# Attention scores as 64-column matmuls in two column tiles of TensorE, issued in two lumps per slot

**Profile.** One profiled execution on the slowest core, in us unless ns is written; L12 is line 12 of the kernel. 1 busy time (PEld: TensorE's weight loads), 2 busy tenths in 40 slices (PEclk: granted clock), 3 DMA queues, 4 the chain that ended last, 5 costly groups with the idle time before them and its releaser, 6 DMA issues. The chain is left out here.

```text
span 3835.5 us, 51359 instructions
## 1 busy us (share of the span) xinstructions
PE 3421.5 (89%) x16992; PEld 2625.8 (68%) x16992; DVE 2030.5 (53%) x3313; ACT 1240.1 (32%) x2647; POOL 1025.9 (27%) x793
## 2 busy tenths in 40 slices
PE   5999789999967869999999999968699999999977
PEld 4888544444436558887888888756588888888744
DVE  6444488888736544455544554454544444444453
ACT  2222255555522112333332332311223333333311
POOL 1333123333310223133232323223422221222120
PEclk8999899999988979999999999989799999999966
DMA  4333400000001011111111111000211111111001
GB/s 139 98 97 95 133 12 16 11 11 16 11 6 66 36 42 33 43 36 46 36 30 44 36 46 31 19 9 3 61 36 55 46 36 54 46 45 45 14 15 44
DMA packets 168740, 162.92 MB, mean 42 GB/s; under 512 B 10576, under 2 KB 142288, under 8 KB 162144
## 3 DMA queue, kind: packets, MB, share of 16 engines
q1 hardware_dynamic: 168672, 162.07, 13.8%
HBM read 123.24 MB, written 38.80 MB: 42 GB/s over the span
## 5 line engine op out<-in xcount | busy, mean ns | idle before, releaser
L843 DVE TENSOR_TENSOR X<-X,at_ps_wo 128x512 f32<-128x512 f32 x256 | 175.8, 687 | 813.9 <-PE at_ps_wo L731 813.9
L731 PE MATMUL at_ps_wo<-at_wo_hi,at_ot_hi 128*128 128x512 f32 x1024 | 434.0, 424 | 82.7 <-DVE at_ot_lo L831 82.7
L675 PE MATMUL at_ps_q<-at_xt_hi,at_wq_hi 128*128 128x512 f32 x1024 | 426.9, 417 | 19.0 <-POOL at_wq_lo L633 19.0
L788 ACT CAST at_ot_hi<-at_ps_pv 128x512 fp32r<-128x512 f32 x256 | 150.1, 586 | 876.6 <-PE at_ps_pv L718 876.3
L675 PE MATMUL at_ps_q<-at_xt_lo,at_wq_hi 128*128 128x512 f32 x1024 | 405.0, 396 | 0.0
L675 PE MATMUL at_ps_q<-at_xt_hi,at_wq_lo 128*128 128x512 f32 x1024 | 404.5, 395 | 0.0
L731 PE MATMUL at_ps_wo<-at_wo_hi,at_ot_lo 128*128 128x512 f32 x1024 | 404.3, 395 | 0.0
L731 PE MATMUL at_ps_wo<-at_wo_lo,at_ot_hi 128*128 128x512 f32 x1024 | 403.4, 394 | 0.0
L653 POOL TENSOR_TENSOR at_prob<-at_prob,at_rc 128x1024 f32<-128x1024 f32 x64 | 121.9, 1904 | 878.0 <-DVE at_rc L871 878.0
L695 PE MATMUL at_ps_sc<-at_k,at_q 128*128 128x64 f32 x2048 | 353.6, 278 | 1.7 <-ACT at_q L776 1.7
L695 PEld LDWEIGHTS at_ps_sc<-at_k,at_q 128*128 128x128 f32 x2048 | 306.2, 193 | 21.0 <-ACT at_q L776 2.9
(11 more groups left out here) (274 smaller groups left out, 7022.3 us busy)
## 6 DMA issues: line engine op xcount, KB each, us to landing
at_v_raw<-v_scratch SPq DMA_DIRECT2D x256, 128.0 KB, 3.0
v_scratch<-kv_vsb SPq DMA_DIRECT2D x32, 512.0 KB, 3.6
kT_scratch<-kv_kts SPq DMA_DIRECT2D x32, 512.0 KB, 4.1
at_wq_raw<-wq_dram SPq DMA_DIRECT2D x16, 1024.0 KB, 5.0
at_k<-kT_scratch SPq DMA_DIRECT2D x64, 256.0 KB, 2.7
at_wo_raw<-wo_dram SPq DMA_DIRECT2D x16, 1024.0 KB, 5.4
kv_kts<-wkv_dram SPq DMA_DIRECT2D x4, 1024.0 KB, 5.8
kv_ct<-ctxT_dram SPq DMA_DIRECT2D x16, 256.0 KB, 4.4
```

What stands on the lines that cost most here:

```text
L675: mm = nc.tensor.matmul(q_ps[h % 2][:, :, :], w[:, r, h, :], x[:, r, 512 * (j % SLOTS):512 * (j % SLOTS) + 512], start=r == 0 and i == 0, ...
L731: mm = nc.tensor.matmul(wo_ps[:, :], x[:, t % 2, h, :], w[:, h, :], start=h == 0 and i == 0, stop=h == GROUP - 1 and i == 2)
L788: nc.scalar.copy(by_sequence(ot_hi, t), pv_of_tile).then_inc(s["othi"], 1)
L843: nc.vector.tensor_tensor(tile, tile, wo_ps[:, :], ALU.add).then_inc(s["xacc"], 1)
```

**Starting point.**

| | value |
|---|---|
| median of the runs | 3827.22 us |
| span of the profiled execution | 3835.5 us |
| TensorE busy (matmul) | 3421.5 us, 89% |
| score matmuls, line 695 | 2048 records, mean 278 ns |
| one-column matmuls, line 694 (L2 only) | 1024 records, mean 232 ns |
| VectorE busy | 2030.5 us, 53% |
| output projection waiting for VectorE (line 731 on 831), 1700 to 2500 us | 45.6 us, 24 times |
| first and last score matmul | 1408.5 and 3616.0 us |

**Reference program.**

```python
# L3: x = x + _L3_xattn_ref(_layernorm(x), ctx, ...)
q = (query @ Wq + bq).reshape(B, L, NKV, G, HDIM)          # NKV = 8, G = 4, HDIM = 128
k_, v_ = jnp.split(kv @ Wkv + bkv, 2, axis=-1)
scores = jnp.einsum('blkgd,bmkd->bkglm', q, k) * scale     # 64 x 64 for each sequence and head
attn = jax.nn.softmax(scores, axis=-1)
o = jnp.einsum('bkglm,bmkd->blkgd', attn, v).reshape(B, L, NHEAD * HDIM)
return o @ Wo + bo
# L2: the same, with q and k RMS-normed over the head's 128 and a mask added to the scores
```

**Change tried.** The stationary operand of a score matmul becomes 64 queries of one head and one sequence. Its result goes to PSUM partitions 0 to 63 for the first sequence of a tile and 64 to 127 for the second, that is to two column tiles of the array, in turn. There are twice as many score matmuls (32 for 16 in a slot). Partitions of the scores are now (sequence, query) and the free axis (tile, head), so queries are stored in the order in which they are projected, and the probabilities' copies and the value matmuls index accordingly, with the same sizes. The one-column matmuls stay at 128 stationary columns, now all eight of a head pair ahead of its sixteen score matmuls. The scores no longer go between the heads of the output projection, but behind it: one lump in t = 2 and one in t = 3.

```diff
-        q = sb("q", [P, TPS * 2, GROUP, S])
+        q = sb("q", [P, GROUP, TPS * P])
-        pt = sb("pt", [P, 2, 2, 256], F32R)
+        pt = sb("pt", [P, 2, 2, 2, P], F32R)
...
-            def scores(m, j, hp, t, transposed):
-                if t == 0:
-                    if rms and transposed is not None:
-                        pe.wait_ge(s["ptlo"], at("ptlo", transposed * 2))
-                    pe.wait_ge(queries_out, m * GROUP + 2 * hp + 2 + queries_lead)
-                    if hp == 0:
-                        pe.wait_ge(s[f"k_in{j % 2}"], (m - j % 2) * 8 + 16)
-                        pe.wait_ge(scores_out, m + scores_lead)
-                for b in range(2):
-                    i = 4 * t + 2 * hp + b
-                    columns = lambda x: x[:, 2 * t + b, 2 * hp:2 * hp + 2, :].rearrange("p h q -> p (h q)")
-                    if rms:
-                        nc.tensor.matmul(rs_ps[:, i:i + 1], columns(sq), ones[:, :], start=True, stop=True)
-                    mm = nc.tensor.matmul(sc_ps[:, i, :], columns(q), k[:, j % 2, P * t + S * b:P * t + S * b + S],
-                                          start=True, stop=True)
-                if hp == 1 and t == TPS - 1:
+            def scores(m, j, hp, transposed):
+                if rms and transposed is not None:
+                    pe.wait_ge(s["ptlo"], at("ptlo", transposed * 2))
+                pe.wait_ge(queries_out, m * GROUP + 2 * hp + 2 + queries_lead)
+                if hp == 0:
+                    pe.wait_ge(s[f"k_in{j % 2}"], (m - j % 2) * 8 + 16)
+                    pe.wait_ge(scores_out, m + scores_lead)
+                heads = (2 * hp, 2 * hp + 1)
+                if rms:
+                    for t in range(TPS):
+                        for h in heads:
+                            nc.tensor.matmul(rs_ps[:, 4 * t + h:4 * t + h + 1], sq[:, h, P * t:P * t + P], ones[:, :],
+                                             start=True, stop=True)
+                for t in range(TPS):
+                    for h in heads:
+                        for b in range(2):
+                            tokens = slice(P * t + S * b, P * t + S * b + S)
+                            mm = nc.tensor.matmul(sc_ps[own(b), 4 * t + h, :], q[:, h, tokens], k[:, j % 2, tokens],
+                                                  start=True, stop=True)
+                if hp == 1:
                     mm.then_inc(s["sc"], 1)
...
                 for b in range(2):
                     for v in (v_hi, v_lo):
-                        mm = nc.tensor.matmul(pv_ps[:, b, 0:256], v[:, j % 2, t, b, :], pt[:, t % 2, b, :],
+                        queries = pt[:, t % 2, :, :, :].rearrange("p n r m -> p (n r) m")[:, :, own(b)]
+                        mm = nc.tensor.matmul(pv_ps[:, b, 0:256], v[:, j % 2, t, b, :], queries,
                                               start=v is v_hi, stop=v is v_lo)
...
                     if h == GROUP - 1:
                         mm.then_inc(s["wo"], 1)
-                    if between[h]:
-                        between[h]()
...
-                    steps = [None] * 5
+                    if old:
+                        output(m - 2, g, j - 2, t)
                     if new and t >= TPS - 2:
                         hp = t - 2
-                        transposed = (m - 1) * TPS + hp if old or soft and hp else None
-                        steps[hp:hp + 4] = [lambda i=i: scores(m, j, hp, i, transposed) for i in range(TPS)]
-                    if old:
-                        output(m - 2, g, j - 2, t, steps)
-                        steps = steps[GROUP:]
-                    for step in filter(None, steps):
-                        step()
+                        scores(m, j, hp, (m - 1) * TPS + hp if old or soft and hp else None)
```

More of the change, by code:

```diff
@@ L535, in stage_attention @@
         if rms:
-            sq = sb("sq", [P, TPS * 2, GROUP, S])
+            sq = sb("sq", [P, GROUP, TPS * P])
             rv, rr = sb("rv", [P, CMB]), sb("rr", [P, CMB])
@@ L542, in stage_attention @@
         pb = lambda name, shape: ctx.enter_context(nc.psum_tensor(f"at{n}_ps_{name}", shape, F32))
-        q_ps = [pb(f"q{i}", [P, TPS * 2, S]) for i in range(2)]
+        q_ps = [pb(f"q{i}", [P, TPS * P]) for i in range(2)]
         sc_ps = pb("sc", [P, CMB, S])
         pt_ps = pb("pt", [P, 512])
+        pairs_ps = pt_ps[:, 0:256].rearrange("p (n m) -> p n m", n=2)
         rs_ps = pt_ps[:, 256:256 + CMB]
@@ L674, in project @@
                     for i, (w, x) in enumerate(((wq_hi, xt_hi), (wq_hi, xt_lo), (wq_lo, xt_hi))):
-                        mm = nc.tensor.matmul(q_ps[h % 2][:, :, :], w[:, r, h, :],
+                        mm = nc.tensor.matmul(q_ps[h % 2][:, :], w[:, r, h, :],
                                               x[:, r, 512 * (j % SLOTS):512 * (j % SLOTS) + 512],
@@ L706, in transpose @@
                 for hp in range(2):
-                    pair = prob[:, j % 2, 4 * t + 2 * hp:4 * t + 2 * hp + 2, :].rearrange("p b k -> p (b k)")
+                    pair = prob[:, j % 2, 4 * t + 2 * hp:4 * t + 2 * hp + 2, :].rearrange("p h k -> p (h k)")
                     tr = nc.tensor.transpose(pt_ps[:, P * hp:P * hp + P], pair, c.ident[:, :])
@@ L717, in values, with output @@
                     for v in (v_hi, v_lo):
-                        mm = nc.tensor.matmul(pv_ps[:, b, 0:256], v[:, j % 2, t, b, :], pt[:, t % 2, b, :],
+                        queries = pt[:, t % 2, :, :, :].rearrange("p n r m -> p (n r) m")[:, :, own(b)]
+                        mm = nc.tensor.matmul(pv_ps[:, b, 0:256], v[:, j % 2, t, b, :], queries,
                                               start=v is v_hi, stop=v is v_lo)
                 mm.then_inc(s["pv"], 1)
-            def output(m, g, j, t, between):
+            def output(m, g, j, t):
                 if t == 0 and j == 0:
@@ L772, in q_rounded @@
                 if rms:
-                    nc.scalar.copy(q[:, :, h, :], q_ps[h % 2][:, :, :]).then_inc(s["q"], 1)
-                    nc.scalar.activation(sq[:, :, h, :], q_ps[h % 2][:, :, :], ACT.Square).then_inc(s["sq"], 1)
+                    nc.scalar.copy(q[:, h, :], q_ps[h % 2][:, :]).then_inc(s["q"], 1)
+                    nc.scalar.activation(sq[:, h, :], q_ps[h % 2][:, :], ACT.Square).then_inc(s["sq"], 1)
                 else:
-                    nc.scalar.activation(q[:, :, h, :], q_ps[h % 2][:, :, :], ACT.Identity,
+                    nc.scalar.activation(q[:, h, :], q_ps[h % 2][:, :], ACT.Identity,
                                          bias=bq[:, bass.ds((g + j // SLOTS) * GROUP + h, 1)]).then_inc(s["q"], 1)
@@ L781, in pt_rounded @@
                 act.wait_ge(s["pv"], at("pv", m * TPS + t - 1))
-                for b in range(2):
-                    nc.scalar.copy(pt[own(b), t % 2, b, :], pt_ps[own(b), 0:256]).then_inc(s["pthi"], 1)
+                for r in range(2):
+                    nc.scalar.copy(pt[own(r), t % 2, :, r, :], pairs_ps[own(r), :, :]).then_inc(s["pthi"], 1)
             def ot_rounded(m, t):
@@ L823, in pt_rest @@
             def pt_rest(m, t):
[L824 to L827, removed]
+                for r in range(2):
+                    dve.wait_ge(s["pthi"], (m * TPS + t) * 2 + r + 1)
+                    nc.vector.tensor_tensor(pt[other(r), t % 2, :, r, :], pairs_ps[own(r), :, :],
+                                            pt[own(r), t % 2, :, r, :].bitcast(F32), ALU.subtract).then_inc(s["ptlo"], 1)
             def ot_rest(m, t):
```

**Effect.** New time over old: 0.9898, so faster.

The changed kernel takes 3791.39 us (median of four runs, 3785.01 to 3793.23) where the kernel before takes 3827.67 us on the same chip: a ratio of 0.9898, 95% interval 0.9884 to 0.9912, 36 us faster. The forecast was 3845 us, on the other side.

A forecast was written before the change was run, and what follows sets the result against it. The prediction took TensorE to bound the kernel in the attention. Minus 6 us for scores with tiles taking turns and plus 26 us for column switches made plus 20 us, 3845 us, range 3742 to 3872.

The forecast's parts named there:

- TensorE bounds the kernel where the change acts: L3 attention: TensorE busy all 300 us of a 300 us window, L2 nearly so; only its time on scores counts.
- A score record costs 0.11 us before, set by the load of 128 columns; a narrow one would cost 0.055: Attention scores per slot: 32 records, 3.6 us before; 64 records with half the weight columns, 3.5 us after.
- If the two column tiles merely take turns it is a wash: Attention scores: twice the records at half the price, minus 0.1 us per slot, 6 us in all.
- side-by-side case: Attention scores: both column tiles' loads and matmuls overlap, 115 us less, with switches near 3740 us; chance four in ten.
- The switches between 128 and 64 columns add 0.2 us a lump: Edges of score lumps: 0.13 us one way, estimated 0.07 back; 128 lumps, 26 us added.
- Breaking up the interleaving frees nothing: Scores moved out of the output projection: no gain, since a record costs 0.11 us there too.
- plus 20 us: Whole kernel: sum of 6 us saved on the scores and 26 us added for switches, giving 3845 us.

**Why the prediction was wrong.**

The main cause of the measured gain is that matmuls to two column tiles overlap when their instructions alternate. Thirty-two score records take 1.15 us, 0.030 us apart on average: in pairs, the record of the second tile 0.007 us behind that of the first, the next pair 0.058 us after this one. With the same instructions ordered by sequence, so that the tiles take turns in halves, they are 0.054 us apart on average and the kernel takes 3881.6 us, 90 more. The gain would be 91 us (3736 us, measured with TensorE's loop written out, against 3828), but 55 of that are lost to a cost that the prediction didn't have: in each iteration the code of TensorE's loop is fetched again.

Step by step:

- "TensorE bounds the kernel where the change acts": right. It is busy throughout L3 before, and the scores' cost showed in the time: in the order by sequence the score records cost 96 us more, and the kernel took 90 us more.
- "A score record costs 0.11 us before, set by the load of 128 columns; a narrow one would cost 0.055": right as the price of one tile. It came from sixteen 64 x 64 records in another stage at half the clock, and the run ordered by sequence measured 0.054.
- "If the two column tiles merely take turns it is a wash", taken as the likeliest case: this is the step that failed. In the changed order they don't take turns: a record costs its own tile 0.058 us as before, and the other tile's record runs beside it. The Trainium skill, "TensorEngine Tiling (Array Packing)", under Key Properties, says that different tiles can execute weight loads and matmuls in parallel; by that the trace agrees, 0.030 us against 0.054. The prediction said that no row of before alternates between two column tiles. That holds for the rows it showed, but one place of the same trace has both tiles one behind the other, in the linear attention stage, where eight records for PSUM partitions 0 to 63 are followed by eight for 64 to 127:

```profile
1099.53 5.42 PE L2013 MATMUL lin_ps_out<-lin_qT,lin_M 128*64 128x512 f32 x16
```

Alone in its tile such a record starts 0.43 us behind the last one and the last one takes 0.59 us, so sixteen in turn would be about 7.0 us (15 x 0.43 + 0.59). They took 5.42: the first four of the second tile start beside the last four of the first. The side-by-side case, which the prediction gave four chances in ten, had this row behind it.

- "Side by side, 1.8 us a slot plus 26 us of switches, 3740 us in all": without the fetch the kernel takes 3736.2 us. The number is closer than its terms. A lump takes 1.27 us where sixteen wide records took 1.8; that is 68 us over 128 lumps, and the terms gave 89. The rest of the 91 us lies mostly in L2, which gained 1.7 us a slot (53 us over 31 slots) where L3 gained 1.2 (38 us); where L2's extra half microsecond comes from was not separated. The stated range ended at 3742 us and so left this case outside, though it had a chance of 0.4.
- "The switches between 128 and 64 columns add 0.2 us a lump": right in kind, low in size. A lump takes 1.27 us with both edges, of which 0.93 + 0.03 are the records and the remaining 0.3 the edges, 13 us more than forecast over 128 lumps. The same section of the Trainium skill says that a change of the tiling mode drains the engine; the first score matmul of a lump starts 0.32 us after the 512-column one ahead of it, which fits that, since the wide scores, put into such lumps, start 0.23 us after theirs.
- "Breaking up the interleaving frees nothing": right within 2 us in L3, wrong in an unforeseen way in L2. With the old, wide scores in lumps, and L2's one-column matmuls in a row ahead of them, the kernel takes 53 us more, since the clock then falls to its lower level behind L2's wait for VectorE (granted 0.92 instead of 0.99). The new scores escape that (0.99 with the loop written out), and why stays open.
- What wasn't in the sum: the code. The change adds 256 instructions to each of TensorE's two attention loops (64 score matmuls of four instructions in four slots). The instruction queue then moves 148 packets of 256 instructions instead of 36. Eighteen waits of 1.5 to 3.6 us, 51 us in all, stand at the branches back, with a lower clock behind them. Writing the loop out took the time from 3791 to 3736 us; doing the same to the kernel before changed nothing (ratio 1.0005). Moving the L3 loop by 150 idle instructions removed exactly its share of the packets (54) and all its waits; moving the old L2 loop by 100 made it show them and cost 30 us, about 9 of them the idle instructions.

So the forecast of a slower kernel rested on one assumption with no row behind it and one against it. Its 6 us off for the wash were rounding (32 x 0.11 and 64 x 0.055 us are both 3.52), and plus 20 us on 3827 is 3847, not 3845; neither mattered. That the measured 3791 us lies halfway between 3740 and 3845 is no partial overlap but two large terms, 91 us of gain and 55 us of fetch. Had the forecast gone the other way, its 3740 us would have been 51 us too low, for a term that could be counted: instructions in the loop, against the packets of the instruction queue, which said "fetched once" before.

The Trainium skill, "Runtime: NRT & Kernel Launch", under Instruction fetch mechanics, gives TensorE an instruction memory of 2048 instructions, refilled in blocks of 256, and says that a taken branch out of a window of two pages forces a fetch. The block size agrees with the packets of 16 KB. The window of two doesn't hold here: loops of 1592 and 1327 instructions, over six blocks long and over five, looped with no packet fetched twice. What the loops and their placements fit is an estimate from that page's 2048: eight blocks, with one fetched ahead, hold a loop that touches seven blocks and not one that touches eight. It needs a start-up of a few instructions ahead of the program, which was not seen directly.

**What to carry to other kernels.**

Small matmuls that go to different column tiles should alternate between the tiles instruction by instruction; grouped by tile, the same work took 90 us more. Before a change adds instructions to a long loop, look at the instruction queue: if its packets equal the program's size, the loop is resident, and both its length and its place decide whether it stays so; if they exceed it, the waits marked "issue" behind the branch are the price, and writing the loop out or moving it can remove them. Small matmuls between large ones may be holding the clock up (that was not isolated here); look at the granted clock after moving them.

**What was not expected of the hardware.**

- A refetched loop costs more than its waits: in L3 31 us of waits and some 15 us at the lower clock behind them. In L2 it costs less, 12 us for 20 us of waits; the output projection's waits for VectorE are 12.6 us shorter there than with the loop written out.
- The place of a loop in the program, moved by 100 instructions that do nothing, is worth 23 us in one attention stage.
- An idle semaphore increment on TensorE takes 0.15 us (the distance in the trace of the run with 150 of them; they showed within a wait of 26.8 us).
- The wide scores in two lumps, with L2's one-column matmuls ahead of them, take the granted clock of L2 from 0.99 to 0.92; why the narrow ones don't was not found.
- Two column tiles also run beside each other where a group of matmuls for one is followed by a group for the other: the first four records of the second group start beside the last four of the first, in the linear attention stage (sixteen records in 5.42 us for about 7.0) and in the scores ordered by sequence.
